# A Mamba block with a mixture of experts: late slot tiles in four token segments, fourteen token tiles summed beside the expert groups

### What does this kernel compute?

```python
# x: 8 sequences x 1024 tokens x 128
x = layernorm(x + mamba(x))                    # in-projection, conv, scan, gate, out-projection
gates = softmax(xf @ router_w)                 # 14 routed experts, 2 shared ones
top_v, top_i = top_k(gates, 2)
masked = masked / (masked.sum(-1) + 1e-9)      # the two gates of each token, normalised
routed = _ffn(xf, rms_w[e], W1[e], W2[e])      # silu(rmsnorm(xf) @ W1) @ W2, 256 hidden
x = layernorm(x + routed_out + shared)         # the sum and norm that end the kernel
```

### What does the change do?

Token tiles 12 and 13 get a level of their own, so the late slot tiles are ordered in four segments in place of three. Tiles 12 and 13 now need groups up to 31, and 14 and 15 all. The sums begin three groups behind group 19 in place of five, at group 22, and fourteen of them stand beside groups 22 to 35. The table chain on VectorE gets eight more steps, and its arrays are a third wider. A pick waits for the groups of its own level.

```diff
-    EARLY_EXPERTS, EARLY_ROWS, EARLY_STEPS = 20, 23, 25
-    TABLE_EXPERTS, TABLE_ROWS = 27, 34
-    NA, NM = 8, 12
+    LEVELS = (8, 12, 14)
+    NA, NM = LEVELS[0], LEVELS[-1]
+    SEGS = len(LEVELS) + 1
...
-    LAST_A, LAST_M = (((TOP_K * n * 4 * P + NR * (P - 1)) // P - 1) // 4 for n in (NA, NM))
+    LASTS = [((TOP_K * n * 4 * P + NR * (P - 1)) // P - 1) // 4 for n in LEVELS]
+    LAST_A = LASTS[0]
+    TABLE_EXPERTS = 13 + 4 * SEGS + SEGS * (SEGS - 1) // 2
+    TABLE_ROWS = TABLE_EXPERTS + 7
...
-    TAIL_FROM = LAST_A + 5
+    TAIL_LEAD = 3
+    TAIL_FROM = LAST_A + TAIL_LEAD
     TAIL_BESIDE = min(NM, GROUPS - TAIL_FROM)
...
-                    if m == NA:
-                        all_returned(LAST_M + 1)
+                    if m in LEVELS:
+                        all_returned(LASTS[LEVELS.index(m) + 1] + 1)
                     pick(m)
...
             for m in range(picks_beside, NT):
-                if m == NM:
-                    all_returned(GROUPS)
+                if m in LEVELS:
+                    all_returned([*LASTS[1:], GROUPS - 1][LEVELS.index(m)] + 1)
                 pick(m)
                 store(stored)
...
-                if t in (NA, NM):
-                    e.tensor_copy(total_a[:] if t == NA else totals[:, 0], now[:]).then_inc(S["early_total"])
+                if t in LEVELS:
+                    e.tensor_copy(total_a[:] if t == NA else totals[:, LEVELS.index(t) - 1], now[:]).then_inc(S["early_total"])
...
-                step(e.tensor_tensor(before, lower.unsqueeze(1).to_broadcast([P, 3, NR, NR]), seg_len[:].unsqueeze(2).to_broadcast([P, 3, NR, NR]), ALU.mult))
+                befores = step(e.tensor_tensor(before, lower.unsqueeze(1).to_broadcast([P, SEGS, NR, NR]), seg_len[:].unsqueeze(2).to_broadcast([P, SEGS, NR, NR]), ALU.mult))
...
-                step(e.tensor_scalar(seg_base[:, 1], seg_base[:, 1], seg_sum[:, 0:1], None, ALU.add))
-                step(e.tensor_scalar(seg_base[:, 2], seg_base[:, 2], seg_sum[:, 0:1], seg_sum[:, 1:2], ALU.add, ALU.add))
+                for k in range(1, SEGS):
+                    after(bases)
+                    for n in range(k):
+                        bases = step(e.tensor_scalar(seg_base[:, k], seg_base[:, k], seg_sum[:, n:n + 1], None, ALU.add))
+                        if n + 1 < k:
+                            after(bases)
```

More of the change, by code:

```diff
@@ L104, in mamba_moe @@
     EARLY_EXPERTS, EARLY_ROWS, EARLY_STEPS = 20, 23, 25
-    TABLE_EXPERTS, TABLE_ROWS = 27, 34
-    NA, NM = 8, 12
+    LEVELS = (8, 12, 14)
+    NA, NM = LEVELS[0], LEVELS[-1]
+    SEGS = len(LEVELS) + 1
     EARLY = (TOP_K * NA * 4 * P - NR * (P - 1)) // P // 8 * 8
     EARLY_GROUPS = EARLY // 4
-    LAST_A, LAST_M = (((TOP_K * n * 4 * P + NR * (P - 1)) // P - 1) // 4 for n in (NA, NM))
+    LASTS = [((TOP_K * n * 4 * P + NR * (P - 1)) // P - 1) // 4 for n in LEVELS]
+    LAST_A = LASTS[0]
+    TABLE_EXPERTS = 13 + 4 * SEGS + SEGS * (SEGS - 1) // 2
+    TABLE_ROWS = TABLE_EXPERTS + 7
     ROUTED_AT = [NC + 2, *range(NC + 3, NC + 13, 2), *range(NC + 13, LAST)]
     FILL_AT = EARLY_GROUPS - 2
-    TAIL_FROM = LAST_A + 5
+    TAIL_LEAD = 3
+    TAIL_FROM = LAST_A + TAIL_LEAD
     TAIL_BESIDE = min(NM, GROUPS - TAIL_FROM)
-    assert TAIL_FROM + NA >= LAST_M + 5
+    assert all(TAIL_FROM + n >= last + TAIL_LEAD for n, last in zip(LEVELS, LASTS[1:]))
     DT_PARTS = {-3: (STEPS[1], (NC - 8, NC)), **{i - 1: ((c0, c0 + 8),) for i, c0 in enumerate(reversed(range(STEPS[2][0], NC - 8, 8)))}}
@@ L244, in mamba_moe @@
         total_a = sb("total_a", [P, NR])
-        totals = sb("totals", [P, 2, NR])
+        totals = sb("totals", [P, SEGS - 1, NR])
         a_rate = sb("a_rate", [P, NH])
@@ L335, in mamba_moe @@
         fill_row = sb("fill_row", [P, NR], I32)
-        count_i = sb("count_i", [P, 2 * NR], I32)
+        count_i = sb("count_i", [P, (SEGS - 1) * NR], I32)
         TPE, TP = EARLY // 8, -(-(SLOT_TILES - EARLY) // 8)
@@ L345, in mamba_moe @@
         early_of, ceil_a = (sb(n, [P, NR]) for n in ("early_of", "ceil_a"))
-        seg_row, seg_len = (sb(n, [P, 3, NR]) for n in ("seg_row", "seg_len"))
+        seg_row, seg_len = (sb(n, [P, SEGS, NR]) for n in ("seg_row", "seg_len"))
         carve, _ = carver(raw[:].rearrange("p k i -> p (k i)"))
@@ L354, in mamba_moe @@
         carve, _ = carver(x_third[:].rearrange("p n i -> p (n i)"))
[L355 to L358, removed]
+        before = carve(SEGS * NR * NR).rearrange("p (s a b) -> p s a b", s=SEGS, a=NR)
+        seg_base, seg_end, seg_row0 = (carve(SEGS * NR).rearrange("p (s r) -> p s r", s=SEGS) for _ in range(3))
+        seg_sum = carve(SEGS)
         in_any, t_segment, t_wrap, t_row = (carve(8)[0:TP, :] for _ in range(4))
[L360 to L364, removed]
+        lower = y_carried[:, 0:NR * NR].rearrange("p (a b) -> p a b", a=NR)
+        carve, _ = carver(y_inside[:])
+        rows_flat, tiles_flat = (carve((SEGS - 1) * NR) for _ in range(2))
+        rows_all, tiles_all = (a.rearrange("p (s r) -> p s r", r=NR) for a in (rows_flat, tiles_flat))
+        is_past, is_in = (m[:].rearrange("p h i -> p (h i)")[0:TP, 0:8 * SEGS * NR].rearrange("p (n r) -> p n r", r=SEGS * NR) for m in mix)
         span = CPB * P
@@ L473, in sync_program @@
             picks_beside = min(NM, GROUPS - len(slots_in) - LAST_A)
-            assert LAST_A + NA >= LAST_M
+            assert all(LAST_A + n >= last for n, last in zip(LEVELS, LASTS[1:]))
             on.wait_ge("dispatched0", NA // 2 * 8 * 16)
@@ L1285, in tables, with step, after @@
                 by_expert = expert_no.unsqueeze(1)
-                def step(made):
-                    made.then_inc(S["table"])
+                steps = [0]
+                def step(instruction):
+                    instruction.then_inc(S["table"])
+                    steps[0] += 1
+                    return steps[0]
+                def after(n):
+                    on.wait_ge("table", n)
                 on.wait_ge("rows_taken", 6 * NT)
                 on.wait_ge("early_table", EARLY_STEPS)
-                on.wait_ge("early_total", 2)
+                on.wait_ge("early_total", len(LEVELS))
@@ L1292, in tables @@
                 on.wait_ge("y_out", NC)
+                on.wait_ge("gated", NC)
                 step(e.tensor_copy(fill_row[:], now[:]))
[L1294 to L1298, removed]
@@ L1299, in tables @@
-                step(e.tensor_tensor(lower, expert_no.unsqueeze(1).to_broadcast([P, NR, NR]), expert_no.unsqueeze(2).to_broadcast([P, NR, NR]), ALU.is_lt))
-                step(e.tensor_scalar(seg_row[:, 1], ceil_a[:], float(P), None, ALU.mult))
[L1301 to L1304, removed]
@@ L1305, in tables @@
-                on.wait_ge("table", 10)
-                step(e.tensor_tensor(before, lower.unsqueeze(1).to_broadcast([P, 3, NR, NR]), seg_len[:].unsqueeze(2).to_broadcast([P, 3, NR, NR]), ALU.mult))
[L1307 to L1311, removed]
@@ L1312, in tables @@
-                on.wait_ge("table", 15)
-                step(e.tensor_scalar(seg_base[:, 1], seg_base[:, 1], seg_sum[:, 0:1], None, ALU.add))
-                step(e.tensor_scalar(seg_base[:, 2], seg_base[:, 2], seg_sum[:, 0:1], seg_sum[:, 1:2], ALU.add, ALU.add))
-                on.wait_ge("table", 17)
-                step(e.tensor_tensor(seg_end, seg_base, seg_len[:], ALU.add))
-                step(e.scalar_tensor_tensor(seg_row0, seg_base, -float(P), seg_row[:], ALU.mult, ALU.add))
-                tn = tile_no[:].unsqueeze(2).to_broadcast([TP, 8, 3 * NR])
@@ L1319, in tables @@
[L1319 to L1341, removed]
-                step(e.tensor_scalar(in_any, in_any, -float(NR * REGION), float(NR * REGION), ALU.mult, ALU.add))
@@ L1343, in tables @@
[L1343 to L1346, removed]
+                last = step(e.tensor_copy(totals[:, SEGS - 2], now[:]))
+                after(last)
+                rows = step(e.scalar_tensor_tensor(rows_all, by_expert.to_broadcast([P, SEGS - 1, NR]), -float(REGION), totals[:], ALU.mult, ALU.add))
+                after(rows)
@@ new lines, in tables @@
+                run(tiles_in(tiles_flat, rows_flat, (SEGS - 1) * NR, P - 1, step, "table", rows))
+                tiles = rows + 3
+                below = step(e.tensor_tensor(lower, expert_no.unsqueeze(1).to_broadcast([P, NR, NR]), expert_no.unsqueeze(2).to_broadcast([P, NR, NR]), ALU.is_lt))
+                step(e.tensor_scalar(seg_row[:, 1], ceil_a[:], float(P), None, ALU.mult))
+                after(tiles)
+                lens = step(e.tensor_tensor(seg_len[:, 1], tiles_all[:, 0], ceil_a[:], ALU.subtract))
@@ new lines, in tables @@
+                for k in range(2, SEGS):
+                    lens = step(e.tensor_tensor(seg_len[:, k], tiles_all[:, k - 1], tiles_all[:, k - 2], ALU.subtract))
+                for k in range(2, SEGS):
+                    begins = step(e.tensor_scalar(seg_row[:, k], tiles_all[:, k - 2], float(P), None, ALU.mult))
+                after(lens)
```

(45 more changed lines are left out.)

### What did one profiled run look like?

How to read it: one execution, slowest core, us unless ns; L and a number is a source line. 1 busy time by engine, 2 the same in 40 slices (tenths; PEclk the granted TensorE clock), 3 DMA queues, 4 the chain that set the end, 5 groups by cost and what they waited for, 6 DMA issues and landing times.

```text
span 743.5 us, 14720 instructions
## 1 busy us (share of the span) xinstructions
PE 629.1 (85%) x4299; PEld 533.4 (72%) x4299; DVE 594.7 (80%) x1745; ACT 444.3 (60%) x1225; POOL 511.8 (69%) x559
## 2 busy tenths in 40 slices
PE   5987788999999999999999999799987888767700
PEld 4676567777877877878878788688887788657600
DVE  4999979999999999999999989655826544567736
ACT  4885687687687687687787776263313122344727
POOL 1144455688778778777778787747777777788862
PEclk9999999999999999999999999899999999989855
DMA  8641111112122212211212210913423333665317
GB/s 316 200 130 41 30 58 38 51 58 64 51 59 63 55 58 59 57 54 55 62 54 58 61 33 28 307 43 81 118 81 107 94 108 101 193 197 155 109 54 267
DMA packets 62639, 70.76 MB, mean 95 GB/s; under 512 B 10335, under 2 KB 45285, under 8 KB 62304
## 3 DMA queue, kind: packets, MB, share of 16 engines
q1 hardware_dynamic: 52656, 52.79, 24.9%
q0 software_dynamic: 8608, 16.87, 6.6%
q10 hardware_dynamic: 1296, 0.16, 0.1%
HBM read 48.55 MB, written 23.01 MB: 96 GB/s over the span
## 4 chain that ended last, share of the span: by engine, by line
PE 35%; issue 15%; POOL 15%; ACT 13%; DVE 7%; DMA 2%; SPq 1%; POOLq 0%; DVEq 0%; ACTq 0%
POOL returned L589 11%; PE bank L850 5%; PE bank L792 5%; PE bank L783 4%; ACT x L899 4%; ACT rows L991 2%; PE bank L837 2%; PE bank L847 2%; PE bank L766 2%; PE bank L799 2%; PE bank L751 2%; POOL dispatched L648 2%; PE bank L854 2%; PE bank L758 2%; PE bank L814 2%
## 5 line engine op out<-in xcount | busy, mean ns | idle before, releaser
L589 POOL DMA_INDIRECT returned<-xT,slots_in x141 | 142.9, 1014 | 44.1 <-issue 41.8
L648 POOL DMA_INDIRECT dispatched<-rows,row_u x128 | 149.6, 1169 | 31.7 <-issue 31.6
L1107 DVE SCALAR_TENSOR_TENSOR xbcT_area<-raw,conv_w,xbcT_area 128x512 f32<-128x512 f32 x162 | 125.7, 777 | 3.2 <-ACT xbcT_area L965 3.2
L910 ACT ACTIVATE raw<-bank 128x512 f32<-128x512 f32 (+1 forms) x71 | 40.7, 589 | 85.7 <-PE bank L718 82.5
L718 PE MATMUL bank<-xT 128*128 128x128 f32 x564 | 75.6, 290 | 17.6 <-DVE xT L1377 16.8
L936 ACT ACTIVATE zs<-bank 128x256 f32<-128x256 f32 x64 | 24.2, 379 | 110.2 <-PE bank L751 110.2
L1115 DVE TENSOR_TENSOR_SCAN decay_area<-decay_area,ident_heads 128x512 f32<-128x512 f32 x64 | 86.9, 1358 | 0.0
L718 PEld LDWEIGHTS bank<-xT 128*128 128x128 f32 x564 | 70.8, 203 | 20.0 <-DVE xT L1377 17.1
L1388 DVE COPY xT<-bank 128x512 f32<-128x512 f32 (+1 forms) x36 | 24.4, 677 | 65.4 <-DMA returned<-xT,slots_in 51.6
L738 PE MATMUL bank<-xbcT_area,raw 128*128 x564 | 72.9, 286 | 0.8 <-ACT raw L910 0.7
L899 ACT ACTIVATE x<-x,shift,rstd 128x128 f32<-128x128 f32 x128 | 52.1, 480 | 35.0 <-DVE shift L1098 35.0
(11 more groups left out here) (225 smaller groups left out, 1516.4 us busy)
## 6 DMA issues: line engine op xcount, KB each, us to landing
decay_area<-decay_rows SPq DMA_DIRECT2D x64, 256.0 KB, 3.3
slots_in<-dispatched SPq DMA_DIRECT2D x141, 64.5 KB, 2.1
hid<-returned SPq DMA_DIRECT2D x18, 256.0 KB, 3.6
xT<-xT_dram SPq DMA_DIRECT2D x8, 512.0 KB, 8.3
x<-x_dram SPq DMA_DIRECT2D x8, 512.0 KB, 7.7
out_dram<-x SPq DMA_DIRECT2D x16, 256.0 KB, 4.8
xT<-returned SPq DMA_DIRECT2D x14, 256.0 KB, 3.8
returned<-xT,slots_in POOLq DMA_INDIRECT x141
```

What stands on the lines that cost most here:

```text
L589: e.indirect_dma_start(returned, bass.IndirectOffsetOnAxis(ap=slots_in[sb_][:, n, D:ROW].bitcast(U32), axis=0), slots_out[b][:, n * P:(n + ...
L648: e.indirect_dma_start(dispatched, bass.IndirectOffsetOnAxis(ap=row_u[t % 2][:, m:m + 1], axis=0), rows[t % 3][:, k, c4, :], None).then_in ...
L1107: e.scalar_tensor_tensor(o, r[:, n:n + W], conv_w[:, k, TAPS - 1 - n:TAPS - n], o, ALU.mult, ALU.add).then_inc(S["conv"])
```

### How long did it take before?

| what | us |
|---|---|
| median of three | 745.13 |
| the profiled execution's own time | 745.25 |
| its span | 743.5 |
| PE busy | 629.1 (85%) |
| DVE busy | 594.7 (80%) |
| ACT busy | 444.3 (60%) |
| POOL busy | 511.8 (69%) |
| PE busy in 720 to 744 | 0.00 |
| PE, DVE, ACT, POOL busy in 600 to 620 | 17.07, 7.66, 4.92, 15.32 |
| PE, DVE, ACT, POOL busy in 680 to 700 | 14.05, 15.77, 9.43, 16.24 |

### What was predicted before the run?

From about 500 us POOL's scatters were taken to bound the kernel, beside the sums a loop of POOL's scales, ACT and DVE. The terms 2.7 - 5.6 = -2.9 us gave 742.2 us, range 739.3 to 745.8.

### What happened to the run time?

New time over old: 0.996, so close to no change.

The changed kernel takes 741.50 us in the median of 20 runs (738.84 to 744.61), the kernel before 744.32 us beside it (741.70 to 746.71): ratio 0.996, 95% interval 0.995 to 0.997. It is faster by 2.8 us; 2.9 us were forecast. The profiled execution has a span of 739.9 us, against 743.5.

The account below looks back on a forecast made before the run.

Parts of the forecast that it names:

- The extra slow pair of groups: Beside the sums: fourteen sums in place of twelve put one more pair at 12.9 against 10.2 us, about 2.7 us later.
- a loop of POOL's scales, ACT, and DVE: Where tiles are summed beside the groups, this loop was claimed to set the pace, 12.9 us for two groups.
- The stage behind the last group: Picks and stores on SP's queue: 20.4 us before, estimated 14.9 us for 4 picks and 12 stores, so 5.6 us go.
- gives much the same: Behind the last group, DVE and ACT have two tiles fewer to sum, claimed to save about as much as SP's queue.
- The wait of 5.24 us: Behind the last group: the wait for the first pick to land, 5.24 us, claimed to stay.
- The longer tables: Near 525 us they cost DVE about 3 us, taken as hidden while POOL runs without a gap.
- The way to be slower: Picks only three groups ahead might cost another 1 us in each of seven pairs: 749.2 us; chance of slower 0.11.

### Why was the prediction right in its sum, and where two of its steps failed?

The forecast was 742.2 us, 2.9 us under the kernel before; 741.5 us and 2.8 us were measured. That they agree to 0.1 us is luck. Of the two terms one was taken from a wrong reason, the other from a wrong mechanism, and in the profiles the two stages give 3.3 - 5.0 = -1.7 us; where the other 1.1 us of the medians' difference lie stays open.

**The main cause.** The kernel is faster because tiles 12 and 13 no longer wait for the last group: the stage behind the last scatter is 18.8 us where it was 23.9. It is the fourth segment that does it, and not the number of sums beside the groups. With four segments and the sums left five groups behind, twelve of them beside the groups, that stage is 18.8 us as well, and the kernel takes 739.55 us, ratio 0.9937. With three segments and the lead of three groups it stays 23.8 us, and the kernel takes 746.41 us, ratio 1.0034. The change as made is a gain of about 5 us from the segment and a loss from the lead: 3.1 us in the profiles (84.3 us against 81.2 from the end of group 21 to the last scatter, with the shorter lead and without it), 2.0 by the medians (741.50 - 739.55).

**The extra slow pair of groups, +2.7 us forecast: near in size, wrong in its reason.** From the end of group 21 to the last scatter the change adds 84.3 - 81.0 = 3.3 us. The prediction took it from fourteen sums beside the groups in place of twelve. But with three segments, the shorter lead and still twelve sums there the stage already grew by 2.4 us: what counts most is how many of GpSimd's scales (two instructions that make the last norm's inverse square root for two tiles) lie ahead of the last scatter: six in place of five in both kernels. The prediction also called the pace beside the sums "a loop of POOL's scales, ACT, and DVE". It is nearly GpSimd's alone. Its timeline shows no gap over 0.31 us there, and VectorE is the one that waits, mostly 1.73 us in a pair, for GpSimd. Fourteen copies added on VectorE, 5.8 us of work, made that stage 0.8 us longer and the kernel some 1.7 us slower, where a loop would have added at least 4.3. Replacing the 1.67 us power in GpSimd's scales by a multiplication of 0.20 us took 7.0 of 8.8 us out of that stage, and 5.2 us out of the kernel's median. A pair with sums costs 12.9 us and one without 10.2. The 2.7 us between them are about 1.9 us for the scale (3.2 us from scatter to scatter across it, where it is 1.28 without) and about 0.7 us for seven other steps from scatter to scatter at 1.38 us in place of 1.28.

**The stage behind the last group, -5.6 us forecast, -5.0 measured: the step that failed in its mechanism.** The prediction took the time of SP's queue, 20.4 us for 22 equal transfers, for its work and scaled it to 16 transfers, 14.9 us. The queue was waiting: a store is issued only when ScalarE has normalised its tile. With six stores moved ahead of the last group's wait, the five issued behind the last pick still took 11.64 us, where eleven had taken 12.82, and the kernel took 741.63 us, no faster than the change by its interval. What sets the end is the landing of the second pick and then ScalarE. In the kernel before it scales three tiles and normalises six from there, 12.8 us (728.17 to 741.0); in the changed one it scales one and normalises four, 7.5 us (730.07 to 737.5). That is 5.3 us less, and 0.5 us of it is lost because the second pick is read 9.0 us after the last scatter in place of 8.5. The remark that the engines' saving "gives much the same" held this term up: the two sums happened to be close. The wait of 5.24 us, too, which the prediction took for the landing of the first pick and left unchanged, is that of the second: the second was issued at 722.43 us and read at 728.17, the first at 720.93 and 724.83. In the changed kernel it is 5.71 us, which is the 0.5 us lost.

Some of ScalarE's work behind the second pick need not wait for its data. In the changed kernel ScalarE stands idle for 6.74 us before the first pick and for 2.79 us before the second:

```profile
726.00 1.28 ACT L926 ACTIVATE hid<-hid,pick_v 128x128 f32<-128x128 f32 x4 [6.74 <-DMA hid<-returned]
730.07 1.28 ACT L926 ACTIVATE xT<-xT,pick_v 128x128 f32<-128x128 f32 x4 [2.79 <-DMA xT<-returned]
```

Tiles 12 and 13 have been summed by 719.6 us, and their scale is ready at 723.1. But their shifts stand behind the sum of tile 14 in VectorE's program, at 729.10, and their normalisations behind the second pick in ScalarE's. No run moved them.

**The longer tables, taken as hidden: so in the profile.** The chain on VectorE takes 11.9 us (518.7 to 530.7) where it took 8.4 (520.7 to 529.1). The stretch that holds it, from the first return scatter to the end of group 21, is 142.5 us against 142.4. GpSimd's only bracket for VectorE right behind the chain, at 533.38, holds the 0.30 us of an issue gap. No kernel with the long tables alone was run.

**The way to be slower, that a pick issued three groups ahead comes too late in each of seven pairs: it came late at the start and cost little.** VectorE waited 6.42 us for the first pick and 1.38 us for the second, at 635 and 642 us, and once more 0.33 us, at 684. GpSimd had rows to scatter meanwhile and waited for nothing. The price of the shorter lead is mostly the scale that moved ahead of the last scatter, 1.9 us, and not the late pick.

### What carries over to other kernels?

When a dependence on the last of a stream is what ends a kernel, first cut what has to wait for it; work that can already run while the last transfer is on its way needs no better place. Before the summed time of a queue is scaled, look at what each entry waits for: a queue that waits for its producers looks like one that is full. And an engine with only issue gaps between its instructions sets the pace even where others look busy beside it, so work added to it ahead of the last item is paid nearly in full: here 7.0 us of 8.8, when it was taken away.

### What did the runs show of the hardware?

The last scatter of 128 rows landed 2.12 us after its start. By the Trainium skill, DMA: Bandwidth & Descriptors, "Anatomy of one DMA", a DMA issued from GpSimd costs about 2.0 us fixed plus its bytes at 436 GB/s, which for the 64 KB of a scatter (128 rows of 512 B) is an estimate of 2.15 us; the trace agrees.

Scatters that started every 1.28 us alone started every 1.38 us where VectorE and ScalarE summed tiles beside them, and with fourteen more copies on VectorE every 1.38 us too (means of 46 steps between scatters from group 22 on, without those across a scale). GpSimd's power of 128x8 values took 1.82 us in place of 1.67 in three of six cases with these copies there, each time when it began 0.1 us behind a copy. The Trainium skill, SBUF — State Buffer, "SBUF: two separate sides", says that a VectorE copy of float32 from SBUF to SBUF shuts GpSimd out of the port pair that both share, so that GpSimd cannot write its descriptors until the copy ends. Both small stretches are compatible with that, but no run here shows it as the cause, and the fourteen copies did not lengthen the steps between scatters.
